# Decoder layer on one core: second input normed early in the preparation, and last outputs split ahead of the feed-forward's norm

**Trace summary.** One profiled execution on the slowest core, in us unless ns is written; L12 is line 12 of the kernel. 1 busy time (PEld: TensorE's weight loads), 2 busy tenths in 40 slices (PEclk: granted clock), 3 DMA queues, 4 the chain that ended last, 5 costly groups with the idle time before them and its releaser, 6 DMA issues.

```text
span 2347.5 us, 70177 instructions
## 1 busy us (share of the span) xinstructions
PE 2171.9 (93%) x29001; PEld 1444.0 (62%) x29001; DVE 1933.6 (82%) x3903; ACT 1593.7 (68%) x2351; POOL 1048.8 (45%) x849
## 2 busy tenths in 40 slices
PE   4689999999999999999999999999977999999998
PEld 2365666566656665666566656665554777777776
DVE  6788888888888888888888888887754887887877
ACT  4477766666667666666666666666545778788786
POOL 3245344534443444344434444453214555545543
PEclk8899999999999999999999999999998999999999
DMA  6577666677766667766666667676422333333332
GB/s 172 139 167 166 149 144 154 156 157 158 152 154 150 146 152 158 160 155 156 147 156 145 151 160 156 156 177 141 98 69 63 100 88 82 105 80 89 99 81 63
DMA packets 477595, 314.14 MB, mean 134 GB/s; under 512 B 292368, under 2 KB 427408, under 8 KB 477328
## 3 DMA queue, kind: packets, MB, share of 16 engines
q1 hardware_dynamic: 474224, 309.95, 56.3%
q10 hardware_dynamic: 3104, 0.34, 0.1%
HBM read 72.69 MB, written 51.38 MB: 53 GB/s over the span
## 4 chain that ended last, share of the span: by engine, by line
PE 65%; DVE 18%; issue 7%; ACT 7%; DMA 1%; SPq 1%; POOL 1%; ACTq 0%; DVEq 0%; POOLq 0%
PE product_bank L1162 14%; PE ybk L1512 10%; PE hbk L1538 9%; PE out_bank L1138 7%; PE tbk L1526 5%; PE score_bank L1085 4%; PE product_bank L1169 4%; ACT prob L850 4%; DVE out_bank L982 4%; DVE odd_mx L948 4%; PE score_bank L1104 3%; PE exp_bank L1123 3%; PE exp_bank L1085 3%; PE exp_bank L1223 3%; DVE att L997 2%
## 5 line engine op out<-in xcount | busy, mean ns | idle before, releaser
L850 ACT ACTIVATE prob<-exp_bank 128x1024 f32<-128x1024 f32 x508 | 518.5, 1021 | 258.1 <-PE exp_bank L1123 250.1
L764 POOL TENSOR_TENSOR xs<-xn,xs 128x1024 f16<-128x1024 f32 x64 | 138.8, 2169 | 624.1 <-ACT xs L874 624.1
L948 DVE TENSOR_REDUCE even_mx<-score_bank 128x8 f32<-128x1024 f32 x256 | 310.6, 1213 | 92.1 <-PE score_bank L1104 92.1
L948 DVE TENSOR_REDUCE odd_mx<-score_bank 128x8 f32<-128x1024 f32 x256 | 310.3, 1212 | 79.7 <-PE score_bank L1104 79.7
L840 ACT ACTIVATE qk<-product_bank,bcol 128x512 f16<-128x512 f32 x256 | 175.6, 687 | 219.9 <-PE product_bank L1162 209.9
L1496 DVE SCALAR_TENSOR_TENSOR ghl<-tbk,lnwc,ghl 128x512 f16<-128x512 f32 x256 | 188.0, 735 | 100.2 <-ACT ghl L1427 100.1
L1538 PE MATMUL hbk<-wfcT,ffn_xhl 128*128 128x512 f16 x1024 | 264.7, 382 | 6.1 <-ACT hid L1433 3.3
L1512 PE MATMUL ybk<-wpT,ghl 128*128 128x256 f16 x2048 | 260.5, 273 | 0.8 <-DVE ffn_y L1481 0.7
L1512 PEld LDWEIGHTS ybk<-wpT,ghl 128*128 128x128 f16 x2048 | 197.8, 98 | 66.0 <-DVE ghl L1496 0.9
L1427 ACT ACTIVATE ghl<-tbk,lnwc 128x512 f16<-128x512 f32 x256 | 174.1, 681 | 68.2 <-PE tbk L1526 68.2
L954 DVE SCALAR_TENSOR_TENSOR qk<-product_bank,bcol,qk 128x512 f16<-128x512 f32 x256 | 184.4, 741 | 29.1 <-ACT qk L840 29.1
(11 more groups left out here) (175 smaller groups left out, 4392.3 us busy)
## 6 DMA issues: line engine op xcount, KB each, us to landing
even_stk<-qk SPq DMA_DIRECT2D x384, 128.0 KB, 2.7
odd_stk<-qk SPq DMA_DIRECT2D x384, 128.0 KB, 2.8
x_scratch<-xn SPq DMA_DIRECT2D x64, 512.0 KB, 4.7
srcs<-in_x SPq DMA_DIRECT2D x32, 512.0 KB, 5.4
ctx_in<-in_ctx SPq DMA_DIRECT2D x32, 512.0 KB, 4.7
srcs<-x_scratch SPq DMA_DIRECT2D x32, 512.0 KB, 5.6
ffn_src<-x_scratch SPq DMA_DIRECT2D x32, 512.0 KB, 3.9
out<-ffn_y SPq DMA_DIRECT2D x32, 512.0 KB, 3.8
```

Source lines behind the costliest of these rows:

```text
L764: nc.gpsimd.tensor_tensor(out, src, hi, ALU.subtract).then_inc(lo_ready, 1)
L850: act.activation(prob[:, p % 3], (sbank if s.max is None and p % 2 else ebank)[:, :, :], ACT.Exp, scale=EXP_SCALE).then_inc(b.exp_done, 1)
L948: dve.tensor_reduce(a.mx[:, g * H:(g + 1) * H].rearrange("p (r e j) -> p r e j", r=2, e=2)[:, :, eight], sbank[:, :, :].rearrange("p r (j ...
```

**Old kernel.**

| what | value |
|---|---|
| time, median of 3 runs (lowest to highest) | 2350.62 us (2349.65 to 2351.87) |
| time of the profiled execution | 2349.46 us |
| span of the profiled execution | 2347.5 us |
| mean granted TensorE clock | 0.987 |
| TensorE matmuls busy | 2171.9 us (93%) |
| VectorE busy | 1933.6 us (82%) |
| ScalarE busy | 1593.7 us (68%) |
| GpSimd busy | 1048.8 us (45%) |
| chain that ended last | PE 65%, DVE 18%, issue 7%, ACT 7%, DMA 1%, SPq 1%, POOL 1% |

**Task.**

```python
def reference(x, ctx_1024, mask, ...):
    def attn(x, Wq, bq, Wk, bk, Wv, bv, Wo, bo):              # 16 heads of 16
        Q, K, V = (proj(Wq, bq), proj(Wk, bk), proj(Wv, bv))
        attn = jax.nn.softmax(jnp.einsum('bhqd,bhkd->bhqk', Q, K) / sqrt(16), axis=-1)
        out = jnp.einsum('bhqk,bhkd->bhqd', attn, V)
        return out.transpose(0, 2, 1, 3).reshape(B, S, D) @ Wo.T + bo
    def xattn(q, k, v, mask, ...):                            # the same with
        scores = jnp.where(mask == 0, jnp.float32(1e-09), scores)   # masked scores
        ...
    def ffn(x, W_fc, ln_w, ln_b, W_proj):
        h = jnp.einsum('btd,hd->bth', x, absmean(W_fc))       # ternary weights
        h = layernorm(jax.nn.gelu(h, approximate=False), ln_w, ln_b)
        return jnp.einsum('bth,dh->btd', h, absmean(W_proj))
    x = x + attn(_layernorm(x), ...)
    x = x + xattn(_layernorm(x), ctx_1024, ctx_1024, mask, ...)
    x = x + ffn(_layernorm(x), W_fc, ln_w, ln_b, W_proj)
    return x
```

**Change tried.** In the slots before slot 0, ScalarE norms and splits the next input ahead of its work on queries and keys, and SyncE issues the transposing DMA of that input before it stacks queries and keys. The turning and splitting of the eight weights is cut in two parts: three weights (turning: six) ahead of slot -1 (turning: ahead of slot -3), the others behind it; the order of some waits inside these parts moves with it. VectorE fills the mask tables ahead of the first weights, where it did so behind slot 1, and primes the second ring of stacks and the values ahead of slot -1, where it did so behind it. At the end, ScalarE splits the outputs of the last job's first half ahead of the feed-forward's first norm, and GpSimd adds the first feed-forward bias after the last slot instead of ahead of it. Nothing else changes.

```diff
--- before.py
+++ after.py
@@ -153,14 +153,16 @@
             att.slots(lambda s: att.gpsimd(pool, s), LAST, LAST + 1)
             mlp.gpsimd(-1)
             att.slots(lambda s: att.gpsimd(pool, s), LAST + 1, LAST + 2)
+            mlp.first_centres()
             mlp.steps(pool, mlp.gpsimd)
 
         @block.scalar
         def _(act):
             prep.load_small(act)
             att.slots(att.scalar, -3, -1)
-            prep.weights_high(act)
+            prep.weights_high(act, 0, 3)
             att.slots(att.scalar, -1, 0)
+            prep.weights_high(act, 3, 8)
             prep.magnitudes(act)
             att.slots(att.scalar, 0, 1)
             prep.projection_out(act)
@@ -176,17 +178,18 @@
             prep.mask_parts(dve)
             att.prime_queries(dve, att.odd, 0, prep.consts)
             att.slots(att.vector, -2, -1)
-            prep.weights_low(dve)
+            prep.mask_tables(dve)
+            prep.weights_low(dve, 0, 3)
+            att.prime_queries(dve, att.even, 1, prep.consts)
+            att.prime_queries(dve, att.odd, 1, prep.consts)
+            att.prime_values(dve, att.even)
+            att.prime_values(dve, att.odd)
             att.slots(lambda s: att.vector(s, late=True), -1, 0)
+            prep.weights_low(dve, 3, 8)
             prep.bias_out(dve)
             prep.mask_out(dve)
-            att.prime_values(dve, att.even)
-            att.prime_queries(dve, att.even, 1, prep.consts)
-            att.prime_values(dve, att.odd)
-            att.prime_queries(dve, att.odd, 1, prep.consts)
             att.slots(lambda s: att.vector(s, prep.ternary, first=True), 0, 1)
             att.slots(lambda s: att.vector(s, prep.tables_out), 1, 2)
-            prep.mask_tables(dve)
             att.slots(att.vector, 2, LAST - 1)
             att.slots(lambda s: att.vector(s, mlp.vector_first), LAST - 1, LAST)
             att.slots(att.vector, LAST, LAST + 2)
@@ -194,8 +197,9 @@
 
         @block.tensor
         def _(pe):
-            prep.turn_weights(pe)
+            prep.turn_weights(pe, 0, 6)
             att.slots(att.tensor, -3, 0)
+            prep.turn_weights(pe, 6, 8)
             prep.bias_products(pe)
             prep.mask_products(pe)
             prep.total(pe)
@@ -320,14 +324,14 @@
                                         base=-(HALF * r + STEP - 1), pattern=[[-2 * STEP, FT // 2], [-STEP * FT, KT]],
                                         channel_multiplier=1).then_inc(consts, 1)
 
-        def turn_weights(pe):
+        def turn_weights(pe, first, last_weight):
             pe.wait_ge(consts, 2)
-            for n, w in enumerate(ORDER):
-                if n == 4:
+            for n in range(first, last_weight):
+                w = ORDER[n]
+                if n == 6:
                     pe.wait_ge(order_done, 1)
                     pe.wait_ge(bias_in, 16 * 9)
                     nc.tensor.matmul(bank[:, TURN[7], 0:2 * KT], identO[:, :], bv_col[:, :], start=True, stop=True).then_inc(bv_turned, 1)
-                elif n == 6:
                     pe.wait_ge(order_done, 3)
                 elif n == 7:
                     pe.wait_ge(bv_split, 2)
@@ -347,12 +351,13 @@
                                                 start=(m == 0 and kt == 0), stop=(m == 2 and kt == KT - 1))
             last.then_inc(bo_mm, 1)
 
-        def weights_high(act):
-            for n, w in enumerate(ORDER):
+        def weights_high(act, first, last_weight):
+            for n in range(first, last_weight):
+                w = ORDER[n]
                 act.wait_ge(w_T, n + 1)
                 nc.scalar.activation(WT[:, w, HI], bank[:, TURN[n], :].rearrange("p (k o) -> p k o", k=KT),
                                      ACT.Copy, scale=WS).then_inc(w_hi, 1)
-            act.wait_ge(w_lo, 1)
+            act.wait_ge(w_lo, 3)
 
         def mask_parts(dve):
             dve.wait_ge(mask_in, 16)
@@ -375,14 +380,16 @@
 
             return t.rearrange("p (c j s d) -> p c j s d", s=2, j=4, d=HD)[:, :, :, side]
 
-        def weights_low(dve):
-            for side in range(2):
-                last = nc.vector.tensor_copy(by_quads(identO[:, :], side), by_heads(ident[:, :], side))
-            last.then_inc(order_done, 1)
-            dve.wait_ge(bias_in, 16 * 9)
-            nc.vector.tensor_scalar(bcol[:, :, :], bcol[:, :, :], WS, None, ALU.mult)
-            for n, w in enumerate(ORDER):
-                if n == 4:
+        def weights_low(dve, first, last_weight):
+            for n in range(first, last_weight):
+                w = ORDER[n]
+                if n == 2:
+                    dve.wait_ge(bias_in, 16 * 9)
+                    nc.vector.tensor_scalar(bcol[:, :, :], bcol[:, :, :], WS, None, ALU.mult)
+                if n == 3:
+                    for side in range(2):
+                        last = nc.vector.tensor_copy(by_quads(identO[:, :], side), by_heads(ident[:, :], side))
+                    last.then_inc(order_done, 1)
                     for o in range(2):
                         dve.wait_ge(w_in[6 + o], 16)
                         for side in range(2):
@@ -743,10 +750,13 @@
 
 
             turn_context()
+            if s.n < 0:
+                turn_input()
             stacks(0)
             stacks(1)
             load_next_context()
-            turn_input()
+            if s.n >= 0:
+                turn_input()
             stacks(2)
             if extra:
                 extra(sp)
@@ -909,6 +919,9 @@
 
 
             split_context()
+            if s.n < 0:
+                normalise(0, 1, 2, 3)
+                split_norm()
             tile(0)
             tile(1)
             split_outputs(a, s.out, 1)
@@ -916,12 +929,15 @@
             exps(0)
             tile(3)
             exps(1)
-            normalise(0, 1)
+            if s.n >= 0:
+                normalise(0, 1)
             exps(2)
-            normalise(2, 3)
+            if s.n >= 0:
+                normalise(2, 3)
             exps(3)
             exps(4)
-            split_norm()
+            if s.n >= 0:
+                split_norm()
             exps(5)
             products_out()
             exps(6)
@@ -929,9 +945,9 @@
             values_out(0)
             values_out(1)
             maxima_in()
+            split_outputs(b, s.exp, 0)
             if extra:
                 extra(-1)
-            split_outputs(b, s.exp, 0)
             masked_weights()
 
 
@@ -1379,6 +1395,16 @@
             wait(pool, xn_ready, 2 * n)
             pool.tensor_tensor(rstd[:, :], ve[:, :], sh.mhalf[:, :], ALU.pow).then_inc(rstd_ready, 1)
 
+        def centres(n, half):
+            pool = nc.gpsimd
+            pool.wait_ge(xlo_ready, n + 1)
+            wait(pool, base_ready, n - 1)
+            pool.tensor_tensor(xc[:, half], src[:, half], sh.c2B[:, :].unsqueeze(1).broadcast_to([P, G, D]),
+                               ALU.add).then_inc(xc_ready, 1)
+
+        def first_centres():
+            centres(0, 0)
+
         def vector_first(dve, m):
             if m == 1:
                 dve_body(-1)
@@ -1406,11 +1432,8 @@
                     pool.wait_ge(shift_ready, q + 1)
                     pool.wait_ge(xc_ready, q + 1)
                     pool.tensor_tensor(y[:, 1 - half], y[:, 1 - half], xc[:, 1 - half], ALU.add).then_inc(base_ready, 1)
-                if here(n):
-                    pool.wait_ge(xlo_ready, n + 1)
-                    wait(pool, base_ready, n - 1)
-                    pool.tensor_tensor(xc[:, 1 - half], src[:, 1 - half], sh.c2B[:, :].unsqueeze(1).broadcast_to([P, G, D]),
-                                       ALU.add).then_inc(xc_ready, 1)
+                if here(n) and not (isinstance(n, int) and n == 0):
+                    centres(n, 1 - half)
 
         def act_body(i):
             act = nc.scalar
@@ -1567,6 +1590,7 @@
 
         part = Program()
         part.load_made, part.first_deviations, part.vector_first = load_made, first_deviations, vector_first
+        part.first_centres = first_centres
         part.steps, part.unrolled, part.load_first, part.await_stores = steps, unrolled, load_first, await_stores
         part.sync, part.gpsimd, part.scalar, part.vector, part.tensor = sp_body, pool_body, act_body, dve_body, pe_body
         return part
```

**After the run.** New time over old: 0.9960, so close to no change.

| | time, us (lowest to highest, runs) | ratio to the kernel before, 95% interval |
|---|---|---|
| before | 2350.32 (2349.61 to 2351.87, 6) | |
| after | 2341.06 (2335.07 to 2346.94, 6) | 0.9960 (0.9944 to 0.9975) |

The change takes 9.3 us off the median, 0.40%. The profiled execution took 2339.37 us, with a span of 2337.4 us and a mean granted clock of 0.986 (before: 2349.46, 2347.5 and 0.987). The runs of the changed kernel lie 12 us apart, so what a single trace shows of 2 or 3 us must be read with care.

A forecast was written before the change was run, and what follows sets the result against it. The prediction took TensorE to bound the steady slots, so only earlier starts count. Start 3, mask tables 5 and end 1 sum to 9 us off 2350.6, written as 2341.8 us, range 2336.5 to 2346.8.

The forecast's parts named there:

- The prediction's term for it: Start of slot 2: moving the mask tables off VectorE's queue behind slot 1 gains 5 us together.
- the parts that it named: Slot 2, mask tables: 4.8 us of TensorE's wait, plus up to 0.9 us from six products at a lower clock.
- 3 us for the early start: Preparation: second input normed first, so slot 0 starts at some 40 to 41 us instead of 43.24; 3 us gained.
- the assumption that an early slot 0 reaches the end in full: Steady slots, left alone by the change: however much earlier slot 0, slot 2 and the feed-forward start reaches the end.
- The end, forecast at 1 us: End of attention, feed-forward start: outputs start 3.5 us sooner, of which 1 us is counted as gain.
- The mechanism was the one forecast: End: first bias, 2.34 us, leaves the path to the last outputs but returns ahead of the next norm's deviations.
- The way to 2352 us: Weights behind slot -1 delay slot 0 about 5 us, late loads hold slot 1: 2352 us; within 0.2% 0.12, slower 0.04.

**Why the prediction held, and where its terms were off.**

**Main cause: the mask tables, 5 to 6 of the 7 to 9 us.** The full change took 9.3 us off the median in one measurement and 7.4 us in another. Moving only the 22 small VectorE operations that fill the mask tables from behind slot 1 to the preparation took the kernel from 2350.7 to 2345.4 us. Putting them back into the changed kernel took it from 2341.3 to 2347.5 us with both on one chip. An earlier measurement with them put back gave 2343.4 us in 5 runs, only 2.4 us over the changed kernel; over all runs of both kernels it is 5.7 us, and why the first came out low is open. This largest part of the gain comes from a move that the title doesn't name. In every trace with the tables behind slot 1, TensorE stood idle for 4.78 us at the start of slot 2, waiting for a VectorE result that stood behind them in the queue; in every trace with them early that wait was gone. The stretch between the last maxima of the scores in slots 1 and 2, as the start of the VectorE operation that negates them, was 29.1 to 30.0 us in five traces with the tables late and 23.1 us in all four with them early, 6 to 7 us less.

**The prediction's term for it was 5 us**, though the parts that it named, 4.78 us of waiting and up to 0.9 us for products at the lower clock, come to 5.7. Both parts were seen, and the whole 5.7 would have been nearer. After the wait the six products took 2.36 us in the trace before and 2.55 to 2.74 us in the four others with the tables late, against 1.47 us with them early; the granted clock from 100 to 120 us rose from 0.91 to 1.00, so stretches at the lower of the two levels (1.2 GHz) gave way to the full one (2.4 GHz). Windows around the wait, before and then after (window, its length, busy us and instructions of PE, PEld, DVE, ACT, POOL, then the granted clock, the DMA share and GB/s), show that the clock fell behind it:

```profile
106.00:111.00 5.00, 0.22 (x8) 0.06 (x2) 4.43 (x22) 0.56 (x1) 0.92 (x2) 1.00 0.77 298
111.00:116.00 5.00, 5.00 (x33) 2.07 (x34) 3.50 (x4) 2.27 (x4) 1.15 (x1) 0.66 0.35 105
```
```profile
106.00:111.00 5.00, 4.11 (x46) 1.87 (x44) 4.01 (x5) 3.79 (x6) 1.90 (x3) 1.00 0.82 309
111.00:116.00 5.00, 4.34 (x96) 3.34 (x100) 4.59 (x8) 4.42 (x8) 0.00 (x0) 1.00 0.74 212
```

By the Trainium skill's page "TensorE: Matmul & The Clock Gate", section "What's actually happening", the throttled state is the default and activity releases it. By that rule closing a gap pays twice, once for the wait and once for the products behind it, and these traces agree.

**The tables cost less where they went, too.** Behind slot 1 the four copies into `pick`, one of the mask tables, took 2.25 us, and in the preparation 0.57 us. In the first place GpSimd was at work on sums at the same time; that this is the reason is likely, but no run separates it. The preparation before shows more clearly what the two engines do to each other. Timeline of the kernel before, VectorE and GpSimd:

```profile
34.21 2.25 DVE L1278 COPY even_stk<-sel 128x4096 f16<-128x4096 f16 x1
...
36.48 4.12 DVE L1278 COPY odd_stk<-sel 128x4096 f16<-128x4096 f16 x1
...
38.41 4.38 POOL L788 TENSOR_TENSOR even_xb<-srcs,boB 128x1024 f32<-128x1024 f32 x1
42.75 2.35 POOL L788 TENSOR_TENSOR odd_xb<-srcs,boB 128x1024 f32<-128x1024 f32 x1
```

GpSimd's low part of the second input, started at 34.62 us, took 3.82 us and ended at 38.44 us, about 2 us behind the end of the first fill (36.46 us). The second fill took 4.12 us and ended at 40.60 us, about 2.2 us after that GpSimd operation, and the next GpSimd operation took 4.38 us where its twin alone took 2.35. The durations fit if each waited for the other's end. The Trainium skill's page "SBUF — State Buffer", section "Who interferes with whom", calls the port pair that the two engines share an exclusive lock, and these rows agree. In the changed kernel the fills stand where GpSimd hardly works; they took 2.3 us each and the low part 2.12 us.

**The step that was too large: 3 us for the early start.** The prediction held that the second input, normed first, would let slot 0 begin 3 us sooner, at 40 to 41 us, and that this would reach the end. Slot 0's products began at 41.31 us instead of 43.24, 1.9 us sooner, and between 41.15 and 42.43 us in the six traces with the changed start. What held them was no longer the transposed input but the products of the preparation, which wait for the last of the five weights moved behind slot -1 (split by 36.7 us) and then ran until 41.45 us. They ran at the lower clock. The twelve bias products and the window from 20 to 40 us, before and then after:

```profile
30.61 1.47 PE L346 MATMUL setup_bank<-WT,bvB 128*128 128x256 f16 x12
20.00:40.00 20.00, 11.54 (x55) 6.79 (x55) 14.59 (x28) 10.85 (x15) 5.38 (x2) 0.91 0.62 172
```
```profile
36.78 2.74 PE L350 MATMUL setup_bank<-WT,bvB 128*128 128x256 f16 x12 [1.42 <-DVE WT L409]
20.00:40.00 20.00, 13.00 (x50) 6.72 (x51) 11.47 (x29) 12.38 (x18) 2.12 (x1) 0.77 0.85 224
```

The bias products took 2.74 us where they had taken 1.47, and the granted clock was 0.77 against 0.91. The prediction counted this work without asking at which clock it would run.

Slot 0's last maxima came 3.1 us sooner in the changed kernel's first trace. Among the traces with the tables late they came 2.1 us sooner on average (70.0 us in three with the changed start, 72.05 us in two without). But the changed start alone, with the mask tables and the end as before, took only 0.25 us off the median (2350.7 to 2350.45 us, 12 runs; ratio 0.9990, interval 0.9980 to 0.9999). So the assumption that an early slot 0 reaches the end in full was not borne out. In slot 1 the lead came and went with the clock. From slot 0's last maxima to slot 1's, six traces took 29.2 to 29.8 us, at a granted clock of 0.83 to 0.91 from 80 to 100 us, and three took 30.7, 32.6 and 32.9 us, at 0.83, 0.74 and 0.76. All three of the long ones have the changed start, but so do three of the short ones.

What the start is worth in the end is not settled. The interval allows 0.2 to 4.7 us. The full change less 5.7 us for the tables and 1.2 to 2.2 us for the end leaves 1.4 to 2.4 us in one measurement and nothing, within 0.5 us, in the other. These differences point to less than the 3 us forecast, but they rest on medians whose noise is of the same size.

**The end, forecast at 1 us, was 1 to 2 us.** The changed end (the last outputs split earlier, the first bias added later) alone took 2.2 us off the median (interval 1.2 to 5.6 us). The kernel with all of the change but the end took 1.2 us longer than with it, a difference that is not clear of the noise. The mechanism was the one forecast: the first bias left the path to the last outputs and came back ahead of the next norm's deviations. Two rows of the chain of waits of the kernel before (start us, us, what; `ahl` is the last outputs' low part, `ffn_ve` the deviations), which start at 1757.04 and 1768.33 us in the changed kernel:

```profile
1766.67 1.11 POOL ahl L764
...
1776.63 0.17 POOL ffn_ve L1377
```

Counted from slot 63's maxima (1734.83 us before, 1728.56 us after), the last outputs' low part started 3.4 us sooner, and the second group's deviations 2.0 us sooner, since the first bias of 2.3 us stands between them now. The 2.0 us are more than 3.4 less 2.3 because the output products in between (24 matmuls) took 4.34 us instead of 5.30, at a granted clock of 0.63 against 0.50. With the end alone changed they took 5.30 us too, and the deviations started 1.2 us sooner. Over all nine traces this stretch is 40.0 us on average with the changed end and 41.3 us without it.

**The way to 2352 us did not come.** The prediction's strongest case against itself was that the weights behind slot -1 hold slot 0 back by 5 us and late loads hold slot 1, which eats the gain. The weights did set the start of slot 0, but at 41.3 us, ahead of the 43.24 us before, and the loads of the third and fourth inputs left 1.5 us sooner than before (42.70 us against 44.16).

**The sum was close partly by luck.** Its terms 3, 5 and 1 make 9 us, and 2350.6 less 9 is 2341.6 us; the 2341.8 us written down is 8.8 us off. By the runs the tables gave 5.7 us, the end 1.2 to 2.2 and the start from nothing to 2.4, so low terms for the tables and the end stood beside a high one for the start. The full change gave 9.3 us in one measurement and 7.4 us in the other, so agreement within 1 us with the first is no proof of the terms.

**What to carry to other kernels.**

Small operations in an in-order queue are charged where they stand: 3 to 5 us of table filling cost about 6 us between two pipeline slots and much less in a stretch in which the same engine waited for loads. There it wasn't free: with only the tables moved, VectorE's first weights began 0.7 us later (17.31 us instead of 16.65), and slot 0's last maxima came 1.9 us later in that trace. Look in the timeline for an engine that the bottleneck waits for, and ask which of its operations ahead of that result are needed only later. When a wait in a preparation is removed, look for the next one to end (here the products moved behind it, and the clock that they run at) before its whole length is counted as gain.

**What the runs showed that was not expected.**

- In the preparation and the first slots, where TensorE is only partly busy, the granted clock falls at different places from run to run. With the same instructions up to slot 64, three traces reached slot 1's last maxima at 98.47, 100.77 and 101.45 us. One trace of a kernel says little about 2 or 3 us there.
- In slot 5 ScalarE waits for a stack's DMA to land (`odd_stk`), for 1.5 us in the trace before and for 2.9 us in that of the kernel with the end alone changed, which has the same instructions there. It was 3.3 us with the start alone changed. Waits view of both, slots 4 and 5 (engine and line, what it waited for, total us, times, longest):

```profile
ACT qk L840 <- DMA odd_stk<-qk: 1.5, 1, 1.5
```
```profile
ACT qk L841 <- DMA odd_stk<-qk: 2.9, 1, 2.9
```

- Two kernels that differ only in the end were 7.0 us apart by their medians, on one chip: 2350.45 us with the start alone changed (12 runs) and 2343.41 us with start and end changed (5 runs). Up to slot 4 their traces lie within 0.3 us of each other. Then the slower one waited 3.3 us for the stack in slot 5, where the faster one had no such wait, and was 1.9 us behind. It lost another 1.6 us between the last maxima of slots 62 and 63 (33.7 us against 32.1), at a granted clock of 0.90 against 0.95. The other 5.3 of the 8.8 us between the two traces arose behind that, where only part can be the changed end. So a good part of what separates single executions arises far from the changed lines.
- Sixteen VectorE operations on 32x1 elements took 2.77 us, 0.17 us for each (2.77 / 16).
